# Ternary weights by Relu and a bfloat16 minimum; all FFN rows transposed by TensorE

## The edit

Three things change together. The weights: after the rounding (which adds `ROUND`), a Relu with a bias of `1 - ROUND` on ScalarE gives max(w + 1, 0) as bfloat16, and VectorE takes the minimum with 2 and subtracts 1; GpSimd no longer clips. The rows: with `BY_DMA = 0` TensorE transposes the integers of every tile (`transpose_hq`, eight blocks of 128x128) into a PSUM bank and ScalarE evacuates them (`evacuate_hqT`); `row_integers` and the DMA transposes are gone. The orders of all engines are written anew, of which the diff shows the head and a steady stretch.

```diff
-BY_DMA = TILES - 4
+BY_DMA = 0
...
+        lift = sb("lift", [P, 1])
...
-        clipped = sems("clipped", 3)
+        lifted = sems("lifted", 3)
...
         def _(pool):
             pool.memset(minus_half[:, :], -0.5)
+            pool.memset(lift[:, :], 1.0 - ROUND)
...
-            def clip_weights(n):
-                pool.wait_ge(rounded[n], 1)
-                pool.tensor_scalar(w_raw[:, n, :], w_raw[:, n, :], ROUND - 1, ROUND + 1,
-                                   ALU.max, ALU.min).then_inc(clipped[n], 1)
...
-            for t in range(6, 11):
-                pairs(t, 0)
-                pairs(t, 1)
-                fold(t - 1, 0)
-                rstd1_of(t + 3)
-                rstd2_of(t - 2)
-                fold(t - 1, 1)
-                skip_pairs(t)
-                add_out_bias(t - 3)
+            for t in range(4, 8):
+                rstd2_of(t)
+                fold(t + 1, 0)
+                pairs(t + 3, 0)
+                fold(t + 1, 1)
+                add_out_bias(t)
+                rstd1_of(t + 5)
+                pairs(t + 3, 1)
+                skip_pairs(t + 2)
...
-            def ternary(n):
-                act.wait_ge(clipped[n], 1)
-                act.activation(w_t[:, n, :], w_raw[:, n, :], ACT.Copy, bias=-ROUND)\
-                   .then_inc(w_ready[n], 1)
+            def lift_weights(n):
+
+                act.wait_ge(rounded[n], 1)
+                if n == 0:
+                    act.wait_ge(setup_ready, 1)
+                act.activation(w_t[:, n, :], w_raw[:, n, :], ACT.Relu, bias=lift[:, :])\
+                   .then_inc(lifted[n], 1)
...
+            def clip_weights(n):
+                dve.wait_ge(lifted[n], 1)
+                dve.tensor_scalar(w_t[:, n, :], w_t[:, n, :], 2.0, 1.0, ALU.min,
+                                  ALU.subtract).then_inc(w_ready[n], 1)
...
+            for t in range(7, 12):
+                conv(t, 2)
+                transpose_v(t + 2, t - 1)
+                conv(t, 3)
+                gate_val(t - 2, 1)
+                transpose_hq(t - 3)
+                conv(t + 1, 0)
+                transpose_xq(t - 1, t + 3)
+                conv(t + 1, 1)
+                project(t - 3)
+                gate_val(t - 1, 0)
+                mix(t)
```

More of the change, by code:

```diff
@@ L427, in _ @@
             skip_pairs(1)
-            rstd1_of(2)
+            rstd1_of(3)
+            pairs(2, 0)
+            rstd2_of(0)
+            add_out_bias(0)
             pairs(2, 1)
+            skip_pairs(2)
             scale_bias(VAL)
[L431 to L438, removed]
+            rstd1_of(4)
             pairs(3, 0)
-            add_out_bias(1)
@@ L441, in _ @@
             fold(2, 0)
-            rstd1_of(4)
-            fold(2, 1)
-            skip_pairs(3)
             rstd2_of(1)
             rstd1_of(5)
+            fold(2, 1)
+            pairs(3, 1)
+            add_out_bias(1)
+            pairs(4, 0)
+            skip_pairs(3)
+            rstd1_of(6)
+            pairs(4, 1)
+            rstd2_of(2)
             fold(3, 0)
-            clip_weights(OUT)
-            rstd1_of(6)
             fold(3, 1)
-            pairs(4, 0)
-            rstd2_of(2)
@@ L473, in _ @@
+            for t in range(4, 8):
[7 more added lines that the diff above has]
+                skip_pairs(t + 2)
+            rstd2_of(8)
+            fold(9, 0)
             pairs(11, 0)
+            rstd1_of(13)
+            fold(9, 1)
+            add_out_bias(8)
             pairs(11, 1)
+            skip_pairs(10)
@@ L475, in _ @@
+            rstd2_of(9)
             fold(10, 0)
-            rstd2_of(9)
+            pairs(12, 0)
+            fold(10, 1)
+            add_out_bias(9)
+            pairs(12, 1)
             rstd1_of(14)
-            fold(10, 1)
             skip_pairs(11)
-            add_out_bias(8)
-            pairs(12, 0)
-            pairs(12, 1)
+            rstd2_of(10)
             fold(11, 0)
-            rstd2_of(10)
+            pairs(13, 0)
             fold(11, 1)
+            add_out_bias(10)
             skip_pairs(12)
-            add_out_bias(9)
@@ L705, in _ @@
             normalise1(3)
-            ternary(VAL)
+            round_weights(VAL)
+            mean_of(4)
+            lift_weights(VAL)
             evacuate_vT(3)
+            centre1(4)
+            seed_gate(0, 0)
+            square1(4)
             quantise_x(0)
[L709 to L713, removed]
             round_weights(OUT)
-            centre1(4)
             centre2(1)
-            square1(4)
@@ L718, in _ @@
-            silu(0, 0)
-            square2(1)
-            seed_gate(0, 1)
             normalise1(4)
             mean_of(5)
+            square2(1)
             centre1(5)
+            dequant_scales(0)
+            evacuate_xqT(0)
             square1(5)
-            silu(0, 1)
[L726 to L731, removed]
+            normalise1(5)
+            silu(0, 0)
+            seed_gate(0, 1)
@@ L732, in _ @@
+            mean_of(6)
+            evacuate_vT(4)
+            centre1(6)
+            dequant_scales(1)
+            square1(6)
+            silu(0, 1)
+            seed_gate(1, 0)
             centre2(2)
             quantise_x(1)
-            seed_gate(1, 0)
             evacuate_xqT(1)
+            lift_weights(OUT)
             square2(2)
             normalise1(6)
+            silu(1, 0)
             mean_of(7)
-            silu(1, 0)
+            evacuate_vT(5)
+            seed_gate(1, 1)
@@ L753, in _ @@
             mean_of(8)
+            evacuate_hqT(0)
+            evacuate_vT(6)
+            silu(2, 0)
+            quantise_x(3)
+            seed_gate(2, 1)
             centre1(8)
+            silu(2, 1)
             square1(8)
[L756 to L764, removed]
+            quantise_hidden(1)
@@ L776, in _ @@
+            silu(3, 1)
+            centre1(9)
+            quantise_x(4)
+            seed_gate(4, 0)
+            evacuate_xqT(4)
+            square1(9)
+            quantise_hidden(2)
+            dequant_scales(4)
+            silu(4, 0)
+            seed_gate(4, 1)
+            centre2(5)
+            square2(5)
             normalise1(9)
             mean_of(10)
-            seed_gate(3, 1)
+            evacuate_vT(8)
             centre1(10)
-            quantise_x(4)
-            square1(10)
@@ L782, in _ @@
[L782 to L806, removed]
+            quantise_x(5)
@@ new lines, in _ @@
+            silu(4, 1)
+            evacuate_hqT(2)
+            seed_gate(5, 0)
+            quantise_hidden(3)
+            evacuate_xqT(5)
+            square1(10)
+            dequant_scales(5)
+            evacuate_hqT(3)
+            for t in range(5, 6):
+                silu(t, 0)
+                seed_gate(t, 1)
+                centre2(t + 1)
+                square2(t + 1)
+                normalise1(t + 5)
+                mean_of(t + 6)
+                evacuate_vT(t + 4)
+                quantise_hidden(t - 1)
+                centre1(t + 6)
+                quantise_x(t + 1)
+                silu(t, 1)
+                evacuate_hqT(t - 1)
+                seed_gate(t + 1, 0)
+                evacuate_xqT(t + 1)
+                square1(t + 6)
+                dequant_scales(t + 1)
@@ L807, in _ @@
+            silu(6, 0)
+            seed_gate(6, 1)
+            centre2(7)
+            square2(7)
             normalise1(11)
-            silu(5, 0)
-            seed_gate(5, 1)
             mean_of(12)
+            evacuate_vT(10)
+            quantise_hidden(5)
             centre1(12)
-            quantise_x(6)
-            square1(12)
[L814 to L819, removed]
@@ L851, in _ @@
-            square1(14)
-            square2(9)
+            centre2(8)
+            square2(8)
+            normalise1(12)
+            centre1(13)
+            evacuate_vT(11)
+            quantise_hidden(6)
+            square1(13)
+            quantise_x(8)
+            silu(7, 1)
+            evacuate_hqT(6)
+            seed_gate(8, 0)
+            evacuate_xqT(8)
+            mean_of(14)
             dequant_scales(8)
-            mean_of(15)
-            quantise_hidden(6)
             silu(8, 0)
@@ L857, in _ @@
             seed_gate(8, 1)
-            row_integers(6)
+            centre2(9)
+            square2(9)
+            normalise1(13)
+            evacuate_vT(12)
+            quantise_hidden(7)
             quantise_x(9)
-            centre2(10)
             silu(8, 1)
+            evacuate_hqT(7)
+            seed_gate(9, 0)
             evacuate_xqT(9)
-            seed_gate(9, 0)
-            normalise1(14)
-            centre1(15)
-            square2(10)
-            evacuate_vT(13)
+            centre1(14)
@@ L868, in _ @@
             dequant_scales(9)
-            quantise_hidden(7)
+            square1(14)
             silu(9, 0)
             seed_gate(9, 1)
-            row_integers(7)
+            centre2(10)
+            mean_of(15)
+            square2(10)
+            normalise1(14)
+            evacuate_vT(13)
```

(344 more changed lines are left out.)

389 lines of the change are left out of this document (126 added, 263 removed).

## The program it belongs to

```python
# x: (16, 128, 256), ctx: (16, 128, 256), k: (16, 256), bias: (128,)
# stage 1: gated long convolution over the last axis, 8 heads in 16 groups (the kernel's tiles)
v = layernorm(x)
kv = v[:, :, :, None, :] * ctx[:, :, None, :, :]      # per tile 8 x 8 pairs of rows, all 16 batches
y = causal_conv(kv, k) + kv * skip                    # by FFT in the reference
x = x + einsum('bhijl,bhil->bhjl', y, ctx)

# stage 2: FFN with 8-bit rows and ternary weights
def bit_linear(x, w, b):
    scale_x = 127.0 / clip(max(abs(x), -1), 1e-5)
    x_dq = clip(round(x * scale_x), -128, 127) / scale_x
    gamma_w = clip(mean(abs(w)), 1e-5)
    w_dq = clip(round(w / gamma_w), -1, 1) * gamma_w
    return x_dq @ w_dq.T + b
h = layernorm(x)
gate = silu(bit_linear(h, gate_w, gate_b)); val = bit_linear(h, val_w, val_b)   # 256 -> 1024
x = x + bit_linear(gate * val, out_w, out_b)                                    # 1024 -> 256
```

## Where the time went without the edit

| | before |
|---|---|
| time, median of 3 runs | 202.98 us (202.52 to 203.44) |
| profiled execution | 202.34 us, span 200.6 us |
| TensorE matmul busy | 170.6 us (85%) |
| VectorE busy | 161.0 us (80%) |
| GpSimd busy | 162.3 us (81%) |
| ScalarE busy | 150.6 us (75%) |
| mean granted TensorE clock | 0.937 of full |

### One profiled run, no edit

How to read it: one execution, slowest core, us unless ns; L and a number is a source line. 1 busy time by engine, 2 the same in 40 slices (tenths; PEclk the granted TensorE clock), 3 DMA queues, 4 the chain that set the end, 5 groups by cost and what they waited for, 6 DMA issues and landing times. The chain is left out here.

```text
span 200.6 us, 3273 instructions
## 1 busy us (share of the span) xinstructions
PE 170.6 (85%) x759; PEld 95.9 (48%) x759; DVE 161.0 (80%) x373; ACT 150.6 (75%) x316; POOL 162.3 (81%) x134
## 2 busy tenths in 40 slices
PE   7686972694964999999999999999999999997652
PEld 7443430352523334655546464656556465664241
DVE  0479981963692379998999989999999999989972
ACT  4555971558585498989879989997988887788950
POOL 0263999999999979999999999999999998361230
PEclk9998896578797599999999999999999999999998
DMA  6799500004000006140710443313031130510002
GB/s 153 268 418 402 197 29 0 2 2 131 0 28 0 0 0 156 32 106 25 185 52 3 136 73 82 78 31 78 28 78 36 44 82 16 107 36 29 26 0 82
DMA packets 20611, 16.20 MB, mean 81 GB/s; under 512 B 13552, under 2 KB 18032, under 8 KB 20080
## 3 DMA queue, kind: packets, MB, share of 16 engines
q1 hardware_dynamic: 20592, 16.00, 27.9%
HBM read 10.75 MB, written 2.10 MB: 64 GB/s over the span
## 5 line engine op out<-in xcount | busy, mean ns | idle before, releaser
L225 POOL TENSOR_TENSOR kv<-vT,ct_all 128x1024 f32<-128x1024 f32 x29 | 62.1, 2157 | 4.5 <-ACT vT L582 4.4
L253 POOL TENSOR_TENSOR sum<-prod 128x512 f32<-128x512 f32 x27 | 34.5, 1276 | 0.0
L646 ACT ACTIVATE silu_g<-g_bank,scales 128x512 f32<-128x512 f32 x30 | 20.5, 683 | 11.5 <-PE v_bank L1536 11.3
L1055 DVE TENSOR_TENSOR hid<-v_bank,silu_g 128x512 f32<-128x512 f32 x30 | 20.7, 689 | 10.4 <-ACT silu_g L646 9.8
L1468 PE MATMUL y_a<-kv,toep 128*128 128x512 f32 x44 | 23.2, 608 | 2.8 <-issue 2.5
L1468 PE MATMUL y_b<-kv,toep 128*128 128x512 f32 x42 | 25.2, 685 | 0.4 <-issue 0.4
L1049 DVE TENSOR_SCALAR v_bank<-bias_rep,inv_x 128x512 f32<-128x512 f32 x30 | 22.5, 750 | 0.2
L1468 PE MATMUL y_c<-kv,toep 128*128 128x512 f32 x42 | 21.7, 597 | 0.0
L407 POOL TENSOR_SCALAR w_raw<-w_raw 128x2048 f32<-128x2048 f32 x3 | 21.2, 7077 | 0.3
L633 ACT ACTIVATE g_bank<-bias_rep,inv_x 128x512 f32<-128x512 f32 x30 | 20.6, 688 | 0.3
L1063 DVE TENSOR_REDUCE hmax<-hid 128x1 f32<-128x1024 f32 x16 | 19.4, 1210 | 0.1
(11 more groups left out here) (123 smaller groups left out, 383.2 us busy)
## 6 DMA issues: line engine op xcount, KB each, us to landing
x_all<-in_x SPq DMA_DIRECT2D x8, 256.0 KB, 3.2
ct_all<-in_ct SPq DMA_DIRECT2D x8, 256.0 KB, 3.8
toep<-in_toep SPq DMA_DIRECT2D x16, 128.0 KB, 2.1
out<-res SPq DMA_DIRECT2D x16, 128.0 KB, 1.8
w_raw<-in_gw SPq DMA_DIRECT2D x1, 1024.0 KB, 8.5
w_raw<-in_vw SPq DMA_DIRECT2D x1, 1024.0 KB, 10.7
bias_rep<-in_bias SPq DMA_DIRECT2D x1, 1024.0 KB, 11.2
w_raw<-in_ow SPq DMA_DIRECT2D x1, 1024.0 KB, 13.0
```

The costliest lines, as they stand in the source:

```text
L225: eng.tensor_tensor(o.rearrange("p (i b j) -> p i b j", i=NH, j=NH), vT[:, t % 2, half * P:(half + 1) * P].rearrange("p (b i) -> p i b", i=NH)
L253: eng.tensor_tensor(sum4[:, t % 2, columns_of(half)], src[:, 0:UNIT], src[:, UNIT:], ALU.add).then_inc(sum4_done[half], 1)
L646: act.activation(silu_g[:, columns_of(half)], gate_bank(t, half)[:, :], ACT.Silu, scale=scales[:, t % 2, 0:1]).then_inc(silu_done[half], 1)
L1055: dve.tensor_tensor(hid[:, t % 2, columns_of(half)], val_bank(t, half)[:, :], silu_g[:, columns_of(half)], ALU.mult)\
```

## Expected

The prediction took GpSimd to bound 20 to 80 us and TensorE 80 to 180 us. From 202.98 us it took 11 for the early stretch, added 9.7 for transposes and took 2 for DMA waits: about 199.7 us, range 194 to 206.

## Measured

The kernel now needs 3.2% less time.

The changed kernel took 196.1 us (median of 4 runs, 195.77 to 196.27), the kernel before 202.75 us beside it (median of 4). The ratio is 0.9676 with a 95% interval of 0.9628 to 0.9724: 3.2% faster, 6.6 us, about twice the 3.3 us forecast, and inside the forecast range.

A forecast was written before the change was run, and what follows sets the result against it.

The forecast's parts named there:

- what the early stretch is worth: From 20 to 80 us, GpSimd loses 21.2 us of clips and the stretch takes 49 us instead of 60: 11 us saved.
- who pays late: From 80 to 180 us TensorE is busy nearly all the time at full clock, so the added transposes lengthen the kernel there.
- the price of a transpose: From 80 to 180 us, 0.11 us each on TensorE, 0.88 us for eight, 9.7 us for 11 tiles.
- waits on the DMA transposes: From 80 to 180 us, some 2 us of waits for the DMA transposes go.
- VectorE's minimum passes: In the early stretch VectorE gains three bfloat16 passes of 2048 columns, estimated at 1 to 2 us each.

## Looking back

### Why the prediction had the direction right and the size wrong

**The main cause.** The gain comes from taking the three float32 clips of 7.08 us off GpSimd. That part alone, in the old orders, took the kernel from 200.9 to 188.4 us. Three equally long GpSimd passes that no other engine waits for, put back where the clips had stood, brought it to 204.1 us. The transposes on TensorE take back about 5 us, and the changed kernel ends 6.6 us ahead (196.1 us).

**Right: what the early stretch is worth.** The prediction held that GpSimd bound the stretch from 20 to 80 us and that 11 of the 21.2 us would come back, since VectorE and TensorE have work there too. Measured with the clips' removal alone: 12.5 us, with a wide interval (the ratio's 0.917 to 0.964 is 7 to 17 us). In the traces of that kernel (its fastest execution) and of the one before, 14.7 us of span went: 7.2 us of TensorE's idle time (30.0 to 22.8 us) and 7.5 us of its busy time (170.6 to 163.1 us). The busy time fell with little change of work because 8.8 us had been lost at half clock, in stretches in which or just before which TensorE had stood waiting; from 32 to 42 us it had been busy only 5.3 us. A wait of TensorE was paid twice.

**Right: who pays late.** The prediction had TensorE as the limit after 80 us. With one of eight transposes kept in tiles 1 to 11 of the changed kernel, 4.3 us of work left TensorE, the steady tile went from 9.74 to 9.34 us and the time from 196.1 to 192.25 us, 3.9 us less. The two were timed on different occasions, and the span in the traces fell by 4.2 us.

**Wrong: the price of a transpose.** This is the term that failed. The prediction priced eight transposes at 0.88 us a tile, 9.7 us in all, from the float32 blocks of the mix, ten in 1.09 us. The transposes added here are bfloat16. Eight take 0.44 us of TensorE, so 12 tiles cost 5.3 us of work; if time follows work as it did when transposes were left out (3.9 us for 4.3), that is an estimated 4.8 us of time. With 4.8 in the place of 9.7, and nothing else changed, the forecast sum gives 194.8 us, 1.3 us from the measured one. The right price stood in the old trace: two bfloat16 transposes of the x rows, 0.28 us long as a record, and the next matmul 0.11 us after their start.

```profile
128.40 0.28 PE L1517 MATMUL z_bank<-ident,xq 128*128 128x128 bf16 x2
128.51 1.08 PE L1466 MATMUL y_b<-kv,toep 128*128 128x512 f32 x2
```

The Trainium skill, page "TensorE: Matmul & The Clock Gate", section on the PE-mode transpose, gives about 275 ns for a 128x128 bfloat16 transpose in one kernel's context. A single record here is 0.22 us long, shorter than that, but back to back each adds only 0.055 us; by the page's figure eight would be an estimated 2.2 us. The measured spacing decides.

**Smaller terms.** The prediction took 2 us off for waits on the DMA transposes. No row showed such waits, and in the trace of the kernel before TensorE waited for these DMAs only 0.5 us in all (ScalarE 0.9 us):

```profile
PE o_bank L1572 <- DMA hqT<-hqi: 0.5, 2, 0.4
```

The term was thus too large, and it made up for a part of the overpriced transposes. With the clips' removal at -12.5 us and the transposes at +4.8 us the sum is -7.7 us, against -6.6 us measured; what is left is smaller than the intervals. VectorE's minimum passes were estimated at 1 to 2 us each; two took 0.74 and 0.68 us, the third 3.54 us (below).

**The role of the new orders.** They were left out of the sum. No run shows that they gain anything beyond making room for the transposes: the old orders with the clips' removal alone are 5 to 8 us faster than the changed kernel. But the transposes need them. Both parts in the old orders took 201.4 us, 5 to 7 us more than in the new ones, though part of that is my placing of the added calls: in a trace of it the first projection waited 5.0 us for a minimum pass, and with the transposes alone TensorE waited for the result of the tile before to leave the one PSUM bank that transposes and projections share. The new orders also cost something at the start. VectorE's list now opens with the sum of a weight matrix, which waits 11.2 us for its DMA, and TensorE waited 4.2 us for this sum:

```profile
11.23 2.29 DVE L954 TENSOR_REDUCE w_sums<-w_raw 128x1 f32<-128x2048 f32 x1 [11.23 <-DMA w_raw<-in_gw]
13.57 0.59 PE L1409 MATMUL o_bank<-w_sums,ones 128*128 128x1 f32 x2 [4.17 <-DVE w_sums L954]
```

In this wait TensorE fell to half clock, which lasted from 13.2 to 20.0 us, and it lost 2.9 us of work in it; in the traced execution of the old orders with the clips' removal alone no matmul ran at half clock. Whether these 2.9 us lie on the path was not tried.

### What to carry to other kernels

Price an added operation by the spacing of the same operation in the same type back to back, not by its record's length and not by its float32 kin. When an engine that feeds TensorE is relieved, count TensorE's low-clock time as part of the gain: half of its busy time in the stretches at half clock can come back beside the idle time. And test the parts of a change one by one: here one part alone was at least 5 us better than the whole.

### What the runs showed of the hardware

The same bfloat16 pass of 2048 columns on VectorE took 0.74, 0.68 and 3.54 us in the changed kernel. The long one began in the second of two folds on GpSimd and met a pairs product behind it. VectorE's and GpSimd's timelines of the kernel after:

```profile
53.46 3.54 DVE L978 TENSOR_SCALAR w_t<-w_t 128x2048 bf16<-128x2048 bf16 x1
...
51.80 2.53 POOL L254 TENSOR_TENSOR sum<-prod 128x512 f32<-128x512 f32 x2
54.26 2.17 POOL L226 TENSOR_TENSOR kv<-vT,ct_all 128x1024 f32<-128x1024 f32 x1
56.37 1.03 POOL L363 TENSOR_TENSOR rstd<-var,minus_half 128x1 f32<-128x1 f32 x1
```

The pass ends at 57.0 us, 0.6 us after the pairs product does at 56.4 us, and the tiny GpSimd operation behind it takes 1.03 us instead of 0.55. This looks as if VectorE got its turn only between two GpSimd instructions, and GpSimd then waited for it; but it did not get it at the first such boundary, at 54.3 us.

The other traces say the same. Six kernels have these passes, 18 in all. Fourteen began while GpSimd was in an instruction, and each of them ended 0.54 to 0.58 us after the end of a GpSimd instruction: ten after the one under way, three after the one that followed it, and the longest, 5.14 us with both parts in the old orders, only after a third one. The one that met no instruction under way took 0.69 us, and the three that followed directly on another pass 0.68 us. It cost time where TensorE needed the weights: there the first projection waited 5.0 us, with the clips' removal alone 2.1 us, for its third pass of 2.07 us. The Trainium skill, page "SBUF — State Buffer", section "Who interferes with whom", says that a VectorE `tensor_scalar` can enter a mode that takes the port pair shared with GpSimd, and that whoever comes second then waits for the whole instruction. The traces agree with the waiting (3.54 us beside 0.68), but four of the fourteen passes waited on past the end of the instruction that was under way. This was read from the traces; no run was made to test it. A pass moved from GpSimd to a fast VectorE mode is cheap only if no long GpSimd instruction is under way.
